# Two-layer convolution attention on eight cores: where the last chunk is summed, the order of copies, the early slots, and products of zeros at the start

## Chip, cores and metric

The kernel runs on the eight cores of one Trainium2 chip. Each core takes two of the sixteen images and does all of the work on them; the cores exchange nothing. The metric is the device time in microseconds of the slowest core.

## What is computed

For each image (64 channels, 64 x 64 pixels) there are two layers. Cut to what matters:

```python
# layer 0: attention over a 3x3 neighbourhood, 8 heads of 8 channels
q = relu(bn(conv1x1(x, wq)));  k = relu(bn(conv3x3(x, wk)));  v = bn(conv1x1(x, wv))
kp = unfold3x3(k) + (pos_h + pos_w)               # nine taps
attn = softmax over taps of sum over 8 channels of q * kp
x1 = relu(bn(sum over taps of attn * unfold3x3(v)))
# layer 1: attention of each pixel over all 4096 pixels, 32 channels
g, theta, phi = Wg x1 + bg, Wt x1 + bt, Wp x1 + bp
y = softmax(theta^T phi) g^T
out = Ww y + bw + x1
```

## The kernel before

Both images of a core lie on the partitions side by side (64 channels each). **Layer 0** goes by eight chunks of 512 pixels, and by four quarters of 1024. TensorE computes q, k and v (q_piece and kv_piece), VectorE multiplies q with k for each tap (products), TensorE sums over the channels of a head (headsums), VectorE and ScalarE make the softmax, and TensorE spreads a tap's weights over the channels of its head (spread). VectorE multiplies the spread weights with v into the ring `av` of nine slots, which gives one term for each tap of a chunk; the nine terms of a chunk have to be added up. For chunks 0 to 6 GpSimd does it, in `acc` (two buffers, one for even and one for odd chunks); for chunk 7 TensorE does, with nine products with the identity into one PSUM bank (accumulate, L577). ScalarE then makes x1 of the chunk (finish_x1).

While the last quarter runs, the projections of **layer 1** begin. TensorE projects theta and phi of a chunk (project, L61), ScalarE keeps the rounded high part in `high` (L76), VectorE the rest in `low` (L84), and SyncE copies high and low parts into `th` and `ph`, which hold high, high, low and high, low, high: three products in one matmul of 96 rows. For image 0 these are six copies of 64 KB for each chunk (copy_near), for image 1 six of 512 KB each after all chunks are there (semaphore far_in). `low` and `high` lie on the memory of `xw` and `kp`; several buffers of layer 1 (`ysb`, `sum_last`, `sums_late`) lie on that of `xw`.

Layer 1 goes by 16 blocks of 512 pixels, eight for each image. Ahead of a block, the maxima of its rows are needed, for a softmax that can't overflow. A block's maxima take 32 **slots**: TensorE makes a 128 x 512 piece of scores (L810), VectorE reduces it (reduce_slot, L963). Then VectorE makes the negated maxima (L970), TensorE transposes them to a **row** (max_row, L819), ScalarE copies the row into four more rows of `th` (L925), so that a score comes out with its maximum subtracted. In the block, 32 tiles t follow each other: the score of 128 x 512 (L898), ScalarE's exponential (L950), sums of six tiles on GpSimd (L774, L777), and weighted sums for three tiles at a time on TensorE (L844, L847). The slots for block g + 1 are made in block g, one a tile, LEAD = 8 slots ahead: eight slots of block 1 stand before block 0. Slots, rows and the two steps of a block's output share four PSUM banks, a ring; `turns` is the order in which they take a bank, written out once, and free_bank waits for the last reader of a bank (four turns before).

All queues are written out by hand in program order; an engine that waits stops everything behind it in its queue. In TensorE's the slots of block 0 come in groups of four, and after the first group projection 6 and after the second projection 7.

Of the kernel before, what the change touches and what calls it, by code (L numbers as in the profile page):

```python
# [7 lines left out]
F32 = mybir.dt.float32  # L8
# [113 lines left out]
class Both:  # L122


    def __init__(self, nc, ctx):
# [30 lines left out]
        self.low_ready = sem("low_ready")  # L156
        self.near_in = [sem(f"near_in{i}") for i in range(COPY_SEMS)]
        self.far_in = sem("far_in")
        self.w_out_mm = sem("w_out_mm")
# [22 lines left out]
def layer0_attention(nc, block, x, consts, both):  # L182
# [4 lines left out]
    with ExitStack() as ctx:  # L187
# [44 lines left out]
        ps = both.ps  # L232
        SPREAD, CONV, QBANK, ACCBANK = 3, 5, 6, 0

        weights_in = sem("weights_in")
# [257 lines left out]
        def _(pool):  # L493
# [3 lines left out]
            for n in range(CHUNKS - 1):  # L497
                for t in range(1, TAPS):
# [6 lines left out]
                    else:  # L505
# [3 lines left out]
                                            ALU.add).then_inc(av_free, 2 if t == 1 else 1)  # L509

        @block.tensor
        def _(pe):
# [70 lines left out]
            q_piece(0)  # L583
# [11 lines left out]
            for u in range(QUARTERS):  # L595
# [40 lines left out]
def layer1_attention(nc, block, out, both):  # L636
# [6 lines left out]
    with ExitStack() as ctx:  # L643
# [66 lines left out]
        def slot_after(g, t):  # L710

            n = SLOTS * (g + 1) + LEAD + t
            return n if n < SLOTS * BLOCKS else None


        ROW_AFTER = LEAD + AFTER_ROW - SLOTS

# [3 lines left out]
        turns = [("slot", n) for n in range(SLOTS)]  # L721
        for n in range(SLOTS, SLOTS + LEAD):
            turns += [("row", 0)] if n == SLOTS + ROW_AFTER + 1 else []
            turns.append(("slot", n))
        for g in range(BLOCKS):
            for t in range(MT):
                turns += [("slot", slot_after(g, t))] if slot_after(g, t) else []
                turns += [("out", g - 1)] if g >= 1 and t == AFTER_OUT else []
# [9 lines left out]
        def _(sp):  # L738
# [3 lines left out]
            for low, to, rows, source in copies(both, 1):  # L742
                sp.dma_start(to[rows, :].bitcast(F32), (both.low if low else both.high)[source, :].bitcast(F32))\
                    .then_inc(far_in, 16)
            for g in range(BLOCKS):
# [10 lines left out]
        def _(pool):  # L756
# [5 lines left out]
            for g in range(BLOCKS - 1):  # L762
                for d in range(SIXES):
# [16 lines left out]
        def _(pe):  # L780
# [19 lines left out]
            def max_slot(n):  # L800
# [5 lines left out]
                if m == CHUNKS and k == 0:  # L806
                    pe.wait_ge(far_in, 6 * 16)
                free_bank("slot", n)
# [60 lines left out]
            for c in range(CHUNKS):  # L869
                for i in range(4):  # L870
# [10 lines left out]
            for n in range(SLOTS, SLOTS + LEAD):  # L881
                if n == SLOTS + ROW_AFTER + 1:
                    max_row(0)
                max_slot(n)

            for g in range(BLOCKS):
# [4 lines left out]
                for t in range(MT):  # L891
# [8 lines left out]
                    if slot_after(g, t):  # L900
                        max_slot(slot_after(g, t))
                    if g >= 1 and t == AFTER_OUT:
# [18 lines left out]
        def _(act):  # L921
# [6 lines left out]
            def copy_sums(f):  # L928
                if f == 0:
                    act.wait_ge(near_in[(CHUNKS - 1) % COPY_SEMS], near_count(CHUNKS - 1))  # L930
                    act.wait_ge(far_in, 6 * 16)
                act.wait_ge(pv_done, STEPS * (f + 1))
# [26 lines left out]
        def _(dve):  # L959
# [60 lines left out]
            negated_maxima(0)  # L1020
            for n in range(SLOTS, SLOTS + LEAD):
                reduce_slot(n)
            dve.wait_ge(consts1_set, 5)

            for g in range(BLOCKS):
                for t in range(MT):
                    if slot_after(g, t):
                        reduce_slot(slot_after(g, t))
                    if g >= 1 and t == AFTER_LAST_SUM:
# [91 lines left out]
```

## Time and profile before

| | before |
|---|---|
| median of 3 runs | 649.6 us (649.56 to 666.09) |
| the profiled execution's own time | 650.21 us |
| its span, slowest core (core 5) | 648.4 us |
| spans of the eight cores | 644.4 to 648.4 us |
| TensorE busy | 612.5 us (94%) |
| VectorE busy | 490.1 us (76%) |
| GpSimd busy | 435.3 us (67%) |
| ScalarE busy | 323.6 us (50%) |

A span runs from a core's first instruction to its last; what lies around it belongs to the program's own time. The busy share is a mean over stages with different limits. Times in the rows are microseconds from the start of the span, on core 5. PE is TensorE, PEld its weight loads, DVE VectorE, ACT ScalarE, POOL GpSimd, SP SyncE (SPq its DMA queue). An fp32 product takes two matmul instructions, so "x6" of L577 are three products.

### The profile page before, as it was taken

Reading aid. Unit: us, or ns where it says so; the run is one execution under the profiler, and the core shown is the slowest. Engines: PE = TensorE matmul, PEld = TensorE weight load, DVE = VectorE, ACT = ScalarE, POOL = GpSimd, SP = SyncE. Lnnn points to the kernel's source line nnn. Section 1 sums busy time; section 2 is a strip of 40 time slices with the busy share of each in tenths; the row PEclk is TensorE's granted clock in tenths of the full one; section 3 lists DMA queues with packets and bytes.
Section 4 is the critical chain, followed back from the end, with each engine's and each line's share of the span. In section 5 each row is a group of like instructions: output and inputs, shape, how many; then the busy total and the mean of one; then the engine's idle time right before and its main releaser. Section 6 shows DMA issues by size and latency. Waiting matters only on the chain.

```text
span 648.4 us, 10865 instructions; the slowest of 8 cores (644.4 to 648.4 us)
## 1 busy us (share of the span) xinstructions
PE 612.5 (94%) x4164; PEld 338.6 (52%) x4164; DVE 490.1 (76%) x781; ACT 323.6 (50%) x608; POOL 435.3 (67%) x218
## 2 busy tenths in 40 slices
PE   3899979788999999999999999999999999999996
PEld 1334445356556555555655555555555655555432
DVE  2379988999798777777777777777877777777454
ACT  2131311315105656566665656656666665656763
POOL 3005647395303988989788897978989788897900
PEclk9999979899967999999999999999999999999999
DMA  8231100002482000000000000000000000000000
GB/s 171 47 76 39 40 1 2 2 2 54 106 180 52 1 1 9 10 1 10 1 10 8 2 9 1 10 0 10 9 2 9 0 9 10 1 9 1 10 8 9
DMA packets 6803, 15.04 MB, mean 23 GB/s; under 512 B 1568, under 2 KB 1568, under 8 KB 6560
## 3 DMA queue, kind: packets, MB, share of 16 engines
q1 hardware_dynamic: 6464, 14.05, 9.7%
q8 instruction: 33, 0.54, 0.3%
q10 hardware_dynamic: 288, 0.31, 0.2%
q14 instruction: 18, 0.15, 0.1%
HBM read 5.96 MB, written 2.10 MB: 12 GB/s over the span
## 4 chain that ended last, share of the span: by engine, by line
PE 85%; DVE 9%; issue 2%; ACT 2%; DMA 1%; SPq 0%; DVEq 0%; ACTq 0%
PE ps L844 25%; PE ps L898 21%; PE ps L810 19%; PE ps L532 6%; PE ps L550 2%; PE ps L856 2%; PE ps L567 2%; DVE av L397 2%; DVE tmax L963 2%; DVE prod L346 2%; PE ps L568 2%; DMA xw<-in_x 1%; PE ps L577 1%; PE ps L819 1%; PE ps L865 1%
## 5 line engine op out<-in xcount | busy, mean ns | idle before, releaser
L963 DVE TENSOR_REDUCE tmax<-ps 128x1 f32<-128x512 f32 x512 | 316.2, 683 | 93.0 <-PE ps L810 92.9
L950 ACT ACTIVATE prob<-ps 128x512 f32<-128x512 f32 x512 | 262.0, 616 | 128.7 <-PE ps L898 128.1
L898 PE MATMUL ps<-th,ph 100*128 100x512 f32 x512 | 214.0, 422 | 1.9 <-ACT prob L950 1.6
L810 PE MATMUL ps<-ph,th 96*128 96x512 f32 x512 | 210.1, 418 | 1.6 <-DVE tmax L963 1.2
L844 PE MATMUL ps<-prob,gt 128*32 128x512 f32 x1024 | 167.1, 598 | 0.0
L898 PEld LDWEIGHTS ps<-th,ph 100*128 100x128 f32 x512 | 96.9, 190 | 94.5 <-issue 63.7
L810 PEld LDWEIGHTS ps<-ph,th 96*128 96x128 f32 x512 | 100.6, 197 | 26.5 <-DVE tmax L963 6.9
L774 POOL TENSOR_TENSOR sums_early<-prob 128x1024 f32<-128x1024 f32 x30 | 71.1, 2371 | 61.6 <-DVE sum_last L977 36.6
L777 POOL TENSOR_TENSOR sums_late<-sums_late,prob 128x1024 f32<-128x1024 f32 x45 | 107.5, 2389 | 6.5
L774 POOL TENSOR_TENSOR sums_late<-prob 128x1024 f32<-128x1024 f32 x45 | 106.9, 2374 | 0.1
L777 POOL TENSOR_TENSOR sums_early<-sums_early,prob 128x1024 f32<-128x1024 f32 x30 | 71.6, 2385 | 13.9 <-ACT prob L950 11.6
L844 PEld LDWEIGHTS ps<-prob,gt 128*32 128x32 f32 x1024 | 34.8, 109 | 80.1 <-issue 47.7
L508 POOL TENSOR_TENSOR acc<-acc,av 128x512 f32<-128x512 f32 x49 | 62.4, 1273 | 11.9 <-DVE av L397 5.6
L847 PE MATMUL ps<-sums_early,ones 128*32 128x512 f32 x128 | 60.9, 598 | 0.0
L847 PE MATMUL ps<-sums_late,ones 128*32 128x512 f32 x128 | 60.7, 598 | 0.0
L508 POOL TENSOR_TENSOR acc<-av 128x512 f32<-128x512 f32 x7 | 8.9, 1274 | 76.1 <-DVE av L397 50.1
L532 PE MATMUL ps<-xw,weights_headsum 128*64 128x512 f32 x224 | 59.4, 649 | 0.2
L397 DVE TENSOR_TENSOR av<-ps,vp 128x512 f32<-128x512 f32 x72 | 46.6, 685 | 12.0 <-PE ps L568 11.0
L346 DVE SCALAR_TENSOR_TENSOR prod<-kp,pos,ps 128x1024 f32<-128x1024 f32 x36 | 45.5, 1274 | 4.2 <-PE ps L550 2.5
L567 PE MATMUL ps<-attn_hi,sel 128*128 128x128 f16 x288 | 38.9, 225 | 10.1 <-DVE attn_lo L380 8.5
L567 PEld LDWEIGHTS ps<-attn_hi,sel 128*128 128x128 f16 x288 | 28.0, 100 | 33.6 <-DVE av L397 13.1
L568 PE MATMUL ps<-attn_lo,sel 128*128 128x128 f16 x288 | 38.5, 224 | 0.0
(82 smaller groups left out, 449.7 us busy)
## 6 DMA issues: line engine op xcount, KB each, us to landing
xw<-in_x SPq DMA_DIRECT2D x16, 297.0 KB, 5.8
out_dram<-osb SPq DMA_DIRECT2D x16, 128.0 KB, 2.3
th<-kp SPq DMA_DIRECT2D x16, 64.0 KB, 2.0
ph<-kp SPq DMA_DIRECT2D x16, 64.0 KB, 2.0
th<-kp SPq DMA_DIRECT2D x2, 512.0 KB, 5.5
ph<-kp SPq DMA_DIRECT2D x2, 512.0 KB, 8.6
sel_f<-in_sel SPq DMA_DIRECT2D x1, 512.0 KB, 12.5
th<-xw SPq DMA_DIRECT2D x8, 64.0 KB, 2.0
```

What stands on the lines that cost most here:

```text
L397: nc.vector.tensor_tensor(av[:, n % AV_RING, :].rearrange("p (a b) -> p a b", b=W), ps[:, spread_bank(n), :].rearrange("p (a b) -> p a b", ...
L508: nc.gpsimd.tensor_tensor(acc[:, n % 2, :], first_term, av[:, slot, :], ALU.add).then_inc(av_free, 2 if t == 1 else 1)
L532: mm = nc.tensor.matmul(ps[C * i:C * i + C, CONV, :].rearrange("p (a b) -> p a b", b=W), wk[:, s, :] if kind == "k" else wv, xw[:, c % X_R ...
L567: nc.tensor.matmul(out, sel[:, grp, :], attn_hi[:, t, :], start=True, stop=False)
L774: nc.gpsimd.tensor_tensor(sums(d), a, b, ALU.add).then_inc(four_added, 1)
L777: nc.gpsimd.tensor_tensor(sums(d), sums(d), c, ALU.add).then_inc(six_added, 1)
L810: nc.tensor.matmul(ps[:, ring_bank("slot", n), :], th[j][0:KR, q0:q0 + P], ph[j][0:KR, (k // 4) * CH:(k // 4 + 1) * CH], start=True, stop= ...
L844: nc.tensor.matmul(ps[CI * (t % 3):CI * (t % 3) + CI, SUMS, :], gt[:, t, g // CHUNKS * CI:(g // CHUNKS + 1) * CI], prob[:, prob_slot(g, t) ...
L847: nc.tensor.matmul(ps[KR:P, SUMS, :], ones[:], z, start=(s == 0), stop=(s == STEPS - 1)).then_inc(pv_done, 1)
L898: nc.tensor.matmul(ps[:, n % SCORE_BANKS, :], ph[j][0:KR + ROWS, t * P:(t + 1) * P], th[j][0:KR + ROWS, cols], start=True, stop=True).then ...
L950: nc.scalar.activation(prob[:, prob_slot(g, t), :], ps[:, (MT * g + t) % SCORE_BANKS, :], ACT.Exp).then_inc(exp_done, 1)
L963: nc.vector.tensor_reduce(tmax[:, m % 2, k % 4, k // 4:k // 4 + 1], ps[:, ring_bank("slot", n), :], AX_X, ALU.max).then_inc(max_free, 1)
```

## The change

Four parts. (1) The terms of taps 1 to 4 of chunk 7 are added to tap 0 by GpSimd, in the buffer for odd chunks; TensorE adds taps 5 to 8 as before and then GpSimd's sum with one more product (add_pool_sum). That product stands in TensorE's queue after the first four slots of block 0, ahead of projection 6. (2) Of the six copies for image 1, the two from `low` are issued first, with the semaphore far_low_in; who only waited for the memory of `xw` to be free waits for these two. (3) Four slots of block 1 stand before block 0, not eight, and the row of block 0 stands after three of them, not seven; after the tiles 3, 9, 15 and 21 of block 0 come two slots instead of one, so that from tile 21 on the lead is eight again. (4) Before its first work, TensorE multiplies the zeros of `yn` with each other five times into a bank that is overwritten later.

```diff
+        POOL_TAPS = 5
...
+            for t in range(1, POOL_TAPS):
+                n = TAPS * (CHUNKS - 1) + t
+                pool.wait_ge(av_ready, n + 1)
+                if t == 1:
+                    pool.wait_ge(x1_ready, CHUNKS - 2)
+                    first_term = av[:, (n - 1) % AV_RING, :]
+                else:
+                    pool.wait_ge(av_free, n)
+                    first_term = acc[:, 1, :]
+                nc.gpsimd.tensor_tensor(acc[:, 1, :], first_term, av[:, n % AV_RING, :],
+                                        ALU.add).then_inc(av_free, 2 if t == 1 else 1)
...
-                if t == 0:
+                if t == POOL_TAPS:
                     pe.wait_ge(both.gt_ready, 3)
                 pe.wait_ge(av_ready, n + 1)
-                mm = nc.tensor.matmul(ps[:, ACCBANK, :], both.const["ident"], av[:, n % AV_RING, :],
-                                      start=(t == 0), stop=(t == TAPS - 1))
-                if t == TAPS - 1:
-                    mm.then_inc(last_acc_mm, 1)
-
+                nc.tensor.matmul(ps[:, ACCBANK, :], both.const["ident"], av[:, n % AV_RING, :],
+                                 start=(t == POOL_TAPS), stop=False)
+            def add_pool_sum():
+                pe.wait_ge(av_free, TAPS * (CHUNKS - 1) + POOL_TAPS)
+                nc.tensor.matmul(ps[:, ACCBANK, :], both.const["ident"], acc[:, 1, :],
+                                 start=False, stop=True).then_inc(last_acc_mm, 1)
+            pe.wait_ge(both.consts1_set, 3)
+            for _ in range(5):
+                nc.tensor.matmul(ps[:, QBANK + 1, :], both.yn[:, 0, :], both.yn[:].rearrange("p a b -> p (a b)"),
+                                 start=True, stop=True)
...
-                    if last and i >= TAPS + 3:
+                    if last and i >= TAPS + 3 + POOL_TAPS:
                         accumulate(i - TAPS - 3)
...
+        FIRST_LEAD, ROW_AT = 4, 3
+        TWO_AFTER = (3, 9, 15, 21)
+        def slots_after(g, t):
+            if g > 0:
+                slots = [SLOTS * (g + 1) + LEAD + t]
+            else:
+                first = SLOTS + FIRST_LEAD + t + sum(i < t for i in TWO_AFTER)
+                slots = range(first, first + 1 + (t in TWO_AFTER))
+            return [n for n in slots if n < SLOTS * BLOCKS]
...
             for low, to, rows, source in copies(both, 1):
+                if low:
+                    sp.dma_start(to[rows, :].bitcast(F32), both.low[source, :].bitcast(F32))\
+                        .then_inc(both.far_low_in, 16)
+            for low, to, rows, source in copies(both, 1):
+                if not low:
+                    sp.dma_start(to[rows, :].bitcast(F32), both.high[source, :].bitcast(F32)).then_inc(far_in, 16)
...
-                        pool.wait_ge(far_in, 6 * 16)
+                        pool.wait_ge(both.far_low_in, 2 * 16)
...
                 if c == 0:
+                    both.add_pool_sum()
+                if c == 0:
                     pe.wait_ge(low_ready, 5)
                     project(nc, pe, both, 6)
```

## Rows read from the trace of the kernel before

**Rows 1.** The page, part 4: who makes up the chain that ended last:

```profile
PE 85%; DVE 9%; issue 2%; ACT 2%; DMA 1%; SPq 0%; DVEq 0%; ACTq 0%
```

**Rows 2.** The same chain of core 5, first 26 us: start, length, what:

```profile
1.57 8.78 DMA xw<-in_x
...
10.48 1.97 PE ps L518 x4
...
12.46 6.85 PE ps L532 x24
...
19.30 0.86 PE ps L518 x4
...
20.27 5.39 PE ps L532 x24
```

**Rows 3.** Timeline, start and length, idle before and its end in brackets: POOL, PE:

```profile
1.07 0.52 POOL L175 MEMSET yn<- 128x512 f32 x1
...
28.03 0.64 PE L550 MATMUL ps<-prod,weights_headsum 128*32 128x128 f32 x16 [2.03 <-DVE prod L346]
```

**Rows 4.** Core 5 by stretches: each engine's busy time, granted clock, DMA share, GB/s:

```profile
30.00:32.00 2.00, 2.00 (x16) 0.49 (x16) 1.46 (x2) 0.00 (x0) 0.00 (x0) 0.50 0.03 8
...
182.00:184.00 2.00, 1.94 (x6) 0.79 (x4) 2.00 (x5) 0.00 (x0) 0.00 (x0) 0.75 0.41 103
...
200.00:202.00 2.00, 2.00 (x6) 1.57 (x5) 1.75 (x3) 1.23 (x4) 0.00 (x0) 0.50 0.00 0
```

**Rows 5.** The chain of core 5 from the last taps to block 0:

```profile
163.26 0.91 PE ps L577 x2
...
170.07 2.63 PE ps L577 x6
...
172.97 2.48 DVE tmax L963 x4
...
175.46 0.66 DVE xw L84
...
197.02 0.91 PE ps L819 x4
...
198.59 0.80 PE ps L898
```

**Rows 6.** Timeline of POOL: the last sums of layer 0, then block 0:

```profile
157.12 8.35 POOL L508 TENSOR_TENSOR acc<-acc,av 128x512 f32<-128x512 f32 x6
...
175.94 3.51 POOL L758 MEMSET ph<- 4x4096 f32 x1 [10.47 <-ACT xb L438]
...
214.17 2.39 POOL L774 TENSOR_TENSOR sums_late<-prob 128x1024 f32<-128x1024 f32 x1
```

**Rows 7.** Timeline of DVE, then one row each of PE and ACT, hand-over:

```profile
162.75 1.28 DVE L397 TENSOR_TENSOR av<-ps,vp 128x512 f32<-128x512 f32 x2
...
170.10 0.69 DVE L397 TENSOR_TENSOR av<-ps,vp 128x512 f32<-128x512 f32 x1 [0.67 <-PE ps L568]
...
193.89 0.19 DVE L970 TENSOR_REDUCE nmax<-tmax 128x4 f32<-128x32 f32 x1
...
194.28 4.88 DVE L963 TENSOR_REDUCE tmax<-ps 128x1 f32<-128x512 f32 x8 [0.20 <-PE ps L810]
...
173.47 1.02 PE L61 MATMUL ps<-xb,consts 128*128 128x512 f32 x2
...
174.53 0.69 ACT L76 ACTIVATE kp<-ps,consts 128x512 fp32r<-128x512 f32 x1 [8.21 <-PE ps L61]
```

**Rows 8.** Timeline of PE in block 0:

```profile
199.19 0.63 PE L810 MATMUL ps<-ph,th 96*128 96x512 f32 x1
...
199.62 0.63 PE L898 MATMUL ps<-th,ph 100*128 100x512 f32 x1
...
204.41 0.40 PE L810 MATMUL ps<-ph,th 96*128 96x512 f32 x1
...
204.65 0.40 PE L898 MATMUL ps<-th,ph 100*128 100x512 f32 x1
```

More of the change, by code:

```diff
@@ L157, in __init__ @@
         self.near_in = [sem(f"near_in{i}") for i in range(COPY_SEMS)]
+        self.far_low_in = sem("far_low_in")
         self.far_in = sem("far_in")
@@ L573, in accumulate @@
                 n = TAPS * (CHUNKS - 1) + t
-                if t == 0:
+                if t == POOL_TAPS:
                     pe.wait_ge(both.gt_ready, 3)
                 pe.wait_ge(av_ready, n + 1)
-                mm = nc.tensor.matmul(ps[:, ACCBANK, :], both.const["ident"], av[:, n % AV_RING, :],
-                                      start=(t == 0), stop=(t == TAPS - 1))
-                if t == TAPS - 1:
-                    mm.then_inc(last_acc_mm, 1)
+                nc.tensor.matmul(ps[:, ACCBANK, :], both.const["ident"], av[:, n % AV_RING, :],
[4 more added lines that the diff above has]
+                                 start=False, stop=True).then_inc(last_acc_mm, 1)
+            both.add_pool_sum = add_pool_sum
+            pe.wait_ge(both.consts1_set, 3)
+            for _ in range(5):
+                nc.tensor.matmul(ps[:, QBANK + 1, :], both.yn[:, 0, :], both.yn[:].rearrange("p a b -> p (a b)"),
+                                 start=True, stop=True)
             pe.wait_ge(weights_in, 16)
@@ L707, in layer1_attention @@
         LEAD = 8
+        FIRST_LEAD, ROW_AT = 4, 3
+        TWO_AFTER = (3, 9, 15, 21)
         AFTER_NMAX, AFTER_ROW, AFTER_ROW_COPY = SLOTS - 1 - LEAD, 30, 30
[L710 to L716, printed above, removed]
+        def slots_after(g, t):
[5 more added lines that the diff above has]
+            return [n for n in slots if n < SLOTS * BLOCKS]
         def prob_slot(g, t):
@@ L721, in layer1_attention @@
         turns = [("slot", n) for n in range(SLOTS)]
-        for n in range(SLOTS, SLOTS + LEAD):
-            turns += [("row", 0)] if n == SLOTS + ROW_AFTER + 1 else []
+        for n in range(SLOTS, SLOTS + FIRST_LEAD):
+            turns += [("row", 0)] if n == SLOTS + ROW_AT else []
             turns.append(("slot", n))
+        turns += [("row", 0)] if ROW_AT >= FIRST_LEAD else []
         for g in range(BLOCKS):
             for t in range(MT):
-                turns += [("slot", slot_after(g, t))] if slot_after(g, t) else []
+                turns += [("slot", n) for n in slots_after(g, t)]
                 turns += [("out", g - 1)] if g >= 1 and t == AFTER_OUT else []
@@ L742, in _ @@
             for low, to, rows, source in copies(both, 1):
-                sp.dma_start(to[rows, :].bitcast(F32), (both.low if low else both.high)[source, :].bitcast(F32))\
-                    .then_inc(far_in, 16)
+                if low:
[4 more added lines that the diff above has]
+                    sp.dma_start(to[rows, :].bitcast(F32), both.high[source, :].bitcast(F32)).then_inc(far_in, 16)
             for g in range(BLOCKS):
@@ L806, in max_slot @@
                 if m == CHUNKS and k == 0:
-                    pe.wait_ge(far_in, 6 * 16)
+                    pe.wait_ge(both.far_low_in, 2 * 16)
+                    pe.wait_ge(far_in, 4 * 16)
                 free_bank("slot", n)
@@ L880, in _ @@
                     project(nc, pe, both, 7)
-            for n in range(SLOTS, SLOTS + LEAD):
-                if n == SLOTS + ROW_AFTER + 1:
+            for n in range(SLOTS, SLOTS + FIRST_LEAD):
+                if n == SLOTS + ROW_AT:
                     max_row(0)
                 max_slot(n)
+            if ROW_AT >= FIRST_LEAD:
+                max_row(0)
             for g in range(BLOCKS):
@@ L899, in _ @@
                                      th[j][0:KR + ROWS, cols], start=True, stop=True).then_inc(score_mm, 1)
-                    if slot_after(g, t):
-                        max_slot(slot_after(g, t))
+                    for n in slots_after(g, t):
+                        max_slot(n)
                     if g >= 1 and t == AFTER_OUT:
@@ L930, in copy_sums @@
                     act.wait_ge(near_in[(CHUNKS - 1) % COPY_SEMS], near_count(CHUNKS - 1))
-                    act.wait_ge(far_in, 6 * 16)
+                    act.wait_ge(both.far_low_in, 2 * 16)
                 act.wait_ge(pv_done, STEPS * (f + 1))
@@ L1020, in _ @@
             negated_maxima(0)
-            for n in range(SLOTS, SLOTS + LEAD):
+            for n in range(SLOTS, SLOTS + FIRST_LEAD):
                 reduce_slot(n)
@@ L1026, in _ @@
                 for t in range(MT):
-                    if slot_after(g, t):
-                        reduce_slot(slot_after(g, t))
+                    for n in slots_after(g, t):
+                        reduce_slot(n)
                     if g >= 1 and t == AFTER_LAST_SUM:
```

## Prediction, made before the change was run

> **What bounds the kernel now.** I read the cores first: spans lie between 644.4 and 648.4 us, and core 5, whose profile is shown, is the slowest. The chain that ended last is TensorE for 85% and VectorE for 9% [rows 1], so the questions are where TensorE is slow or waits, and where VectorE paces it. The change touches nothing of blocks 1 to 15, so I read the chain only up to the first score of block 0 at 198.59 [rows 5]. The profiled execution took 650.2 us, its span 648.4, so 1.8 us lie around it; the median of the runs is 649.6, so I take what the terms save off 649.6 for the forecast (off 650.2 it is the same sum 0.6 higher). Four stretches matter.
>
> Start: TensorE waits for the first image rows until 10.48, since DMA is the chain until then. The first four projections take 1.97 us and the first 24 convolution matmuls 6.85; the same forms a little later take 0.86 and 5.39 [rows 2]. So TensorE begins at half rate, though the granted clock of the windows gives no lower level there, and loses 1.11 + 1.46 = 2.57 us, which means some 5.1 us of running at half rate.
>
> Last two chunks of layer 0: from 163.26 to 170.07 five steps of 1.36 us follow each other, a spread (a tap's attention weights multiplied onto all channels) and an accumulation of 0.91 on TensorE, while VectorE's tap waits 0.67 us for each spread [rows 5, 7]. A tap that needn't wait takes 0.64 (two in 1.28) [rows 7].
>
> Hand-over: VectorE's 32 maxima of block 0 run from 172.97 without a gap worth naming to the negated maxima at 193.89, then eight early slots of block 1 follow from 194.28 at 0.61 each; TensorE's transposed row of maxima comes only at 197.02, the first score 1.57 later [rows 5, 7]. VectorE is the bound there, and the granted clock falls to 0.50, that is 1.2 of 2.4 GHz, after this waiting [rows 4].
>
> Block 0: TensorE has a score and a slot in turn, 0.43 apart at the lower clock and 0.24 at the full one [rows 8]. It runs without gaps, so work added here costs its length.
>
> **Zeros multiplied at first.** Five products of zeros are issued as soon as GpSimd has cleared the zero tile, at 1.59 us [rows 3]. One is a full fp32 product like an accumulation, so 0.91 at full rate [rows 5] and about 1.8 at half. If the half-rate time is again 5.1 us from the first matmul, 2.8 of them run in it and 2.2 more take 2.0 us: they end at about 1.7 + 5.1 + 2.0 = 8.8. The data come at 10.48, so the zeros delay nothing and TensorE idles 1.7 us. Even all five at half rate end at 10.8, 0.3 late. If the clock holds through this idle time, the 2.57 us come back; the second chunk's image isn't what is late next, since its rows are ahead of the third and fourth chunk's and of the constants in the queue. Bounds: a loss of 0.3 (all five at half rate and nothing gained) to a gain of 2.57. The nearest row on idle time is the 2.03 us before the first head sums, after which the clock was at 0.50 [rows 3, 4]; 1.7 is shorter, so I take 2.57 and keep the fall as a rival.
>
> **The last chunk's sum.** Taps 0 to 4 go to GpSimd, taps 5 to 8 stay on TensorE, and one more product adds GpSimd's sum. Off TensorE go five accumulations, on it comes one. The last four taps then come 0.64 apart instead of 1.36, which saves 4 x 0.72 = 2.9; accumulation 5 still stands ahead of the last spread and gives about 0.4 back. So the first maxima come 2.5 earlier, near 170.5. GpSimd finishes chunk 6 at 157.12 + 8.35 = 165.47 with 1.39 per add, then it was idle until 175.94 [rows 6]: four adds end at 171.05. The new wait for them is in TensorE's queue behind the first four slots, which end at about 173.47 - 2.5 = 171.0 [rows 7], so it waits some 0.1 us, and its product takes 0.91. Queued behind it are projection 6, ScalarE's high part and VectorE's low part: projection 6 starts at 172.0 instead of 173.47, the high part at 173.1 instead of 174.53 [rows 7], the low part at 174.0 instead of 175.46 [rows 5]. VectorE, ready at 172.95, idles one microsecond there, and from then on it is the bound as before. Gain 1.45. Bounds: 2.5, if projection 6 weren't held up; a loss of 2.4, if each add took the 2.39 of the larger add in block 0 [rows 6] (sum at 175.0, projection 6 at 175.9). The adds of the same size just before are the nearest row, so 1.45 stands. The Trainium skill (GPSIMD Engine Reference, section Engine selection) puts elementwise sums on VectorE, as GpSimd is about half as fast with two inputs. Rows 6 and 7 show such a ratio (1.39 against 0.64); on VectorE the four adds would lengthen the engine that paces this stretch by 2.6 us and turn the 1.45 into a loss, on GpSimd they fill idle time.
>
> TensorE also idles more in 170 to 180, so its clock may fall one step of the maxima earlier than the 182 to 184 of now [rows 4]. Slots with a projection between them then fall behind VectorE's 0.61; I take 0.3 off for it.
>
> **Half the early slots inside block 0.** Four slots, not eight, come ahead of block 0, and the row stands after three of them. Its bank was last read by a reduction: now by the fourth early slot's, which ends at 194.28 + 4 x 0.61 = 196.72; then by the last one of block 0's maxima, done before 193.89 [rows 7]. What is late next is the negated maxima, at 194.08. The row moves from 197.02 to 194.2 or so, the first score with it: 2.7 gained. The four slots return as double slots at tiles 3, 9, 15 and 21 of block 0: one at the low clock, 0.43, three at 0.24, together 1.15 [rows 8]. VectorE has 36 x 0.61 = 22 us of reductions where a block takes some 28 ((648.4 - 198.59) / 16), so it isn't the bound over the block, but may be for some tiles. Net 1.55. Bounds: 2.7 (the slots lie in waits) and 0.3 (each costs VectorE's 0.61, 2.44 in all).
>
> **Low parts first.** The same six copies in another order, with a semaphore of their own for two. Copies were over before 200 to 202, when DMA was at 0.00 [rows 4]; the first wait that the new order relieves is GpSimd's third sum, at 214.17 [rows 6]. Zero, with nothing to gain or lose: first needs of the others come seven blocks later.
>
> **Sum.** 2.57 + 1.45 + 1.55 - 0.3 = 5.3 us: 649.6 becomes 644.3 (650.2 becomes 644.9).
>
> **Rivals.** (1) The clock falls again between the zeros and the data, or soon after. For it: the row with 2.03 us idle. Against it: 1.7 is shorter, and TensorE has just been dense. The Trainium skill (TensorE: Matmul & The Clock Gate, HAM oscillation) describes bursts that each begin at half rate because of waits between them; rows 3 and 4 agree with it for one wait. The zeros' gain is then 0 to 1: 646.4 at 0.5.
> (2) The double slots cost VectorE's price, since the ring has four banks and TensorE issues in order: 644.3 + 1.3 = 645.6. For it: scores and slots at 0.48 a pair are already faster than 0.61. Against it: weighted sums between them let VectorE catch up.
> (3) The sum of GpSimd is late and TensorE's queue stands: at 2.39 an add 644.3 + 1.45 + 2.4 = 648.2. Against it: 1.39 in the six adds before.
> (4) Slower than before: with five accumulations gone, TensorE waits for VectorE in the last taps, and the clock falls there as it does later in the hand-over. If it is at 0.50 from about 161 on, the last six spreads take 0.9 each (5.4), four accumulations 7.2 at 1.8, four slots 1.7, GpSimd's product 1.8, projection 6 2.0: projection 6 ends near 179.7, not 174.5, the low part some 5.2 late. With 2.57 + 1.55 gained elsewhere: 649.6 + 1.1 = 650.7. It decides against the change from a fall before about 162; one at 168 still leaves a gain. Against it: spreads and projections kept the clock full in the same mix before.
> (5) The later stages of layer 0 shift against the clock's changes: each half-rate stretch met or missed there costs or gives about 1 to 1.5 us, by the 2.57 at the start and the length of the stretch; this widens the range, and two missed ones on top of 644.3 make 641.5.
>
> **How the numbers follow.** Forecast (643 to 645.5) 0.50, rival 1 0.17, rival 2 0.12, rival 3 0.05, rival 4 0.05, rival 5 to the fast side 0.11. The range 641.0 to 648.0 takes in all but rivals 3 and 4 and a little of the rest, about 1 in 10 to 2 in 10 left out. Two per cent, 13 us, is about what a measurement of this kernel can tell from no change; no case reaches it, so faster 0.02, same 0.96, slower 0.02.
>
> **What would show it.** Zeros: products of zeros from 1.7 to about 9, then four first projections in 0.86 to 1.0 and 24 convolution matmuls in about 5.4. Sum: four GpSimd adds ending near 171 minus what the start gained, and a VectorE wait of about 1 us ahead of the first low part in the hand-over. Slots: row of maxima right after the negated maxima, 36 reductions in block 0, its length up by 1.1. Copies: nothing moves. Wrong it is if the first matmuls still run at half rate, if TensorE waits over 0.5 us ahead of GpSimd's product, or if block 0 grows by over 2 us.

## The result, and the profile after

The changed kernel takes 644.7 us (median of four runs, 644.4 to 646.5) against 649.6 for the kernel before in the same comparison: a ratio of 0.9932, 95% interval 0.991 to 0.9955. The forecast was 644.3, with a range of 641.0 to 648.0. Runs in which the cores of one die ran longer at a lower granted clock are left out of this and every comparison below, which leaves two runs and no interval to the kernel with the early slots alone.

The profiled execution took 644.7 us, its span 642.9; core 4 is now the slowest. Who makes up the chain that ended last has not changed from [rows 1]:

```profile
PE 85%; DVE 9%; issue 2%; ACT 2%; DMA 1%; SPq 0%; DVEq 0%; ACTq 0%
```

So the shares of the whole span tell nothing here, and the stages must be read one by one. The chain of core 4, first 18 us, against [rows 2]: the first projections take 1.08 instead of 1.97, the first 24 convolution matmuls 5.15 instead of 6.85.

```profile
1.56 9.00 DMA xw<-in_x
...
10.70 1.08 PE ps L532 x4
11.78 5.15 PE ps L546 x24
```

TensorE's timeline (start, length, in brackets the idle time before and what ended it) shows why: five products of zeros, ten instructions, end at 8.54, and then it idles 2.15 us. The wait that [rows 3] showed ahead of the first head sums is still there, with the same 2.03:

```profile
1.65 6.89 PE L604 MATMUL ps<-yn 128*128 128x512 f32 x10 [1.65 <-POOL yn L176]
...
10.70 1.08 PE L532 MATMUL ps<-xw,weights_headsum 128*64 128x512 f32 x4 [2.15 <-DMA xw<-in_x]
...
25.65 0.65 PE L564 MATMUL ps<-prod,weights_headsum 128*32 128x128 f32 x16 [2.03 <-DVE prod L348]
```

The same wait has the same consequence as in [rows 4]. Core 4 by stretches (busy time of TensorE, its weight loads, VectorE, ScalarE, GpSimd; granted clock; DMA share; GB/s): the clock is 0.50 just behind the first head sums. It is at 1.00 behind the last taps, in 168 to 170, falls in 176 to 178, and full rate is back between 196 and 198:

```profile
28.00:30.00 2.00, 2.00 (x20) 0.60 (x16) 1.08 (x1) 0.00 (x0) 0.00 (x0) 0.50 0.00 0
...
168.00:170.00 2.00, 2.00 (x8) 0.98 (x6) 2.00 (x4) 0.00 (x0) 0.43 (x1) 1.00 0.42 99
...
176.00:178.00 2.00, 2.00 (x10) 1.75 (x10) 2.00 (x5) 0.00 (x0) 0.00 (x0) 0.76 0.47 112
...
196.00:198.00 2.00, 2.00 (x7) 1.54 (x6) 1.88 (x4) 1.21 (x3) 0.00 (x0) 0.62 0.64 131
...
198.00:200.00 2.00, 2.00 (x10) 1.62 (x9) 2.00 (x4) 2.00 (x4) 1.90 (x1) 1.00 0.00 0
```

The chain of core 4 from the last taps to block 0, against [rows 5]: three accumulations (L591), four slots (L844), GpSimd's sum (L597), projection 6 (L61), the high part (L76) and the low part (L84) stand end to end, and the row of maxima (L853) starts at 190.09 with the first score (L936) 1.74 later.

```profile
165.08 2.63 PE ps L591 x6
167.71 0.94 PE ps L844 x4
168.65 0.97 PE ps L597 x2
169.61 0.87 PE ps L61 x2
...
170.51 0.69 ACT kp L76
171.23 0.75 DVE xw L84
...
190.09 1.08 PE ps L853 x4
...
191.83 0.80 PE ps L936
```

GpSimd's timeline, against [rows 6]: its four adds end at 168.44, 0.2 us before TensorE comes to them (its slots end at 168.65). VectorE's, against [rows 7]: four taps in 2.48 without a wait, a new idle time of 0.76 ahead of the low part, and the negated maxima at 189.76.

```profile
162.94 1.27 POOL L522 TENSOR_TENSOR acc<-av 128x512 f32<-128x512 f32 x1
164.36 4.08 POOL L522 TENSOR_TENSOR acc<-acc,av 128x512 f32<-128x512 f32 x3
```

```profile
162.10 2.48 DVE L399 TENSOR_TENSOR av<-ps,vp 128x512 f32<-128x512 f32 x4
...
167.99 2.48 DVE L1001 TENSOR_REDUCE tmax<-ps 128x1 f32<-128x512 f32 x4 [2.18 <-PE ps L844]
171.23 0.75 DVE L84 SCALAR_TENSOR_TENSOR xw<-ps,consts,kp 128x512 fp32r<-128x512 f32 x1 [0.76 <-ACT kp L76]
...
189.76 0.19 DVE L1008 TENSOR_REDUCE nmax<-tmax 128x4 f32<-128x32 f32 x1
```

TensorE in block 0, against [rows 8]: a double slot at the lower clock, 0.85 ahead of the score behind it, and a later score at the full one.

```profile
194.99 1.05 PE L844 MATMUL ps<-ph,th 96*128 96x512 f32 x2
195.84 0.63 PE L936 MATMUL ps<-th,ph 100*128 100x512 f32 x1
...
199.66 0.40 PE L936 MATMUL ps<-th,ph 100*128 100x512 f32 x1
```

From such start times each core's span can be cut into stages: start of the first projections; of the first tap product; of the first softmax maxima; of the fourth quarter's; of the first maximum of block 0; of the first low part behind it; of the negated maxima; of the row; of the first score; end. Lengths in us, the slowest core of either kernel:

| stage, up to | before, core 5 | after, core 4 | difference | forecast |
|---|---|---|---|---|
| first projections (data land) | 10.48 | 10.70 | +0.22 | 0 |
| first tap product | 16.12 | 13.52 | -2.60 | -2.57 |
| first softmax maxima | 15.70 | 15.71 | 0 | 0 |
| fourth quarter's maxima | 101.09 | 100.97 | -0.12 | 0 |
| first maximum of block 0 | 29.58 | 27.09 | -2.49 | -2.5 |
| first low part | 2.40 | 3.24 | +0.84 | +1.05 |
| negated maxima | 18.52 | 18.53 | +0.01 | +0.3 |
| row of maxima | 2.93 | 0.33 | -2.60 | -2.7 |
| first score | 1.77 | 1.74 | -0.03 | 0 |
| end | 449.81 | 451.07 | +1.26 | +1.15 |

The sum is -5.51, the difference of the spans. It exceeds the 4.9 between the medians by 0.6, as the profiled execution of the kernel before took 650.2, 0.6 above its median. From core to core the data land between 8.8 and 10.7 us, and the first softmax maxima come 14.1 or 15.7 us after the first product. Differences of less than a microsecond between two kernels are therefore read from the stages below, the medians beside them. The clock in the hand-over, on all eight cores: before, it falls 9.6 to 10.1 us after the first maximum of block 0 and full rate is back 4.4 to 4.9 us after the first score; now 8.8 to 9.1 and 5.5 to 5.7. In both kernels it stays at 0.50 for 20.5 us; the first score comes 1.8 us sooner after the first maximum, the fall only 0.9, so that more of the half rate lies in block 0.

### The profile page after: what moved, and what is told of

Same layout as the page of the kernel before. It is cut to its first block, busy times and chain, and to the rows that moved or that the text cites. A ratio compares the mean times of both kernels' runs of the same rounds, so it can differ in the third digit from the quotient of the medians.

```text
span 642.9 us, 10877 instructions; the slowest of 8 cores (639.1 to 642.9 us)
## 1 busy us (share of the span) xinstructions
PE 612.4 (95%) x4166; PEld 339.5 (53%) x4166; DVE 489.1 (76%) x781; ACT 324.0 (50%) x608; POOL 440.3 (68%) x222
## 4 chain that ended last, share of the span: by engine, by line
PE 85%; DVE 9%; issue 2%; ACT 2%; DMA 1%; SPq 0%; DVEq 0%; ACTq 0%
PE ps L878 25%; PE ps L936 22%; PE ps L844 19%; PE ps L546 6%; PE ps L564 2%; PE ps L890 2%; DVE av L399 2%; PE ps L581 2%; DVE prod L348 2%; PE ps L582 1%; DMA xw<-in_x 1%; DVE tmax L1001 1%; PE ps L853 1%; PE ps L69 1%; PE ps L899 1%
## 5 line engine op out<-in xcount | busy, mean ns | idle before, releaser
L936 PE MATMUL ps<-th,ph 100*128 100x512 f32 x512 | 213.8, 422 | 1.8 <-ACT prob L988 1.6
L844 PE MATMUL ps<-ph,th 96*128 96x512 f32 x512 | 208.7, 416 | 1.0 <-DVE tmax L1001 0.9
L936 PEld LDWEIGHTS ps<-th,ph 100*128 100x128 f32 x512 | 97.1, 191 | 94.1 <-issue 63.7
L844 PEld LDWEIGHTS ps<-ph,th 96*128 96x128 f32 x512 | 100.7, 197 | 24.2 <-DVE tmax L1001 4.5
L546 PE MATMUL ps<-xw,weights_headsum 128*64 128x512 f32 x224 | 57.7, 631 | 0.2
```

The source lines that it names most:

```text
L546: mm = nc.tensor.matmul(ps[C * i:C * i + C, CONV, :].rearrange("p (a b) -> p a b", b=W), wk[:, s, :] if kind == "k" else wv, xw[:, c % X_R ...
L844: nc.tensor.matmul(ps[:, ring_bank("slot", n), :], th[j][0:KR, q0:q0 + P], ph[j][0:KR, (k // 4) * CH:(k // 4 + 1) * CH], start=True, stop= ...
```

## The experiments

Twelve kernels ran. The first four each do one part of the change alone. Theory: the terms of the sum are separate and have the sizes forecast. The rivals are those of the prediction.

### Zeros alone

```diff
+            pe.wait_ge(both.consts1_set, 3)
+            for _ in range(5):
+                nc.tensor.matmul(ps[:, QBANK + 1, :], both.yn[:, 0, :], both.yn[:].rearrange("p a b -> p (a b)"),
+                                 start=True, stop=True)
```

> Of the four parts only the products of zeros. Theory (each part gains in its own stretch, and the gains add): the first four projections and 24 convolution matmuls lose their half rate, all later stages keep their length, so 2.6 us less than the kernel before, about 647.0. Rival (the gain at the start is given back, since the clock falls elsewhere in layer 0 for a longer time): within 0.7 us of the kernel before.

646.7 us against 649.6: 0.996 (0.9945 to 0.9975), so -2.9. From data to first tap product seven cores take 13.53, as in the changed kernel, where the kernel before takes 14.95 to 16.46. The eighth, core 0, takes 15.23. Its TensorE timeline shows the rival in the act: the zeros end at 7.61, TensorE idles 2.54, the first projections still run at 1.08, but the 24 convolution matmuls take 7.04 instead of the 5.35 of core 1.

```profile
1.66 5.95 PE L584 MATMUL ps<-yn 128*128 128x512 f32 x10 [1.66 <-POOL yn L175]
10.15 1.08 PE L518 MATMUL ps<-xw,weights_headsum 128*64 128x512 f32 x4 [2.54 <-DMA xw<-in_x]
11.03 7.04 PE L532 MATMUL ps<-xw,weights_headsum 128*64 128x512 f32 x24
```

The gain is shown, and that the wait behind the zeros can take it away; on the slowest core of this run and of the changed kernel it did not.

### The shared sum alone

```diff
+        POOL_TAPS = 5
...
+            for t in range(1, POOL_TAPS):
...
-                                      start=(t == 0), stop=(t == TAPS - 1))
+                                 start=(t == POOL_TAPS), stop=False)
...
+                if c == 0:
+                    both.add_pool_sum()
```

> Only the last chunk's sum shared by GpSimd and TensorE. Theory: the first maxima 2.5 us earlier, then VectorE idle for 0.8 us ahead of the first low part of the hand-over, so 1.7 us less than before, about 647.9. Rival (the hand-over is bound by the copies and GpSimd's sum, not by VectorE): the first score moves by less than 0.5 us, 649.2 or more.

648.85 us against 649.57, ten runs: 0.9991 (0.9981 to 1.0), so -0.7 and not -1.7. Up to the first low part the stages are those of the changed kernel on every core (27.1 and 3.26), so 1.65 is won there. But the last stage has grown from 449.5-449.9 to 450.4-450.8. In the stretches of core 4, whose first score comes at 196.67, the clock falls in 178 to 180 and is not back before 203, 6.5 us after that score:

```profile
178.00:180.00 2.00, 2.00 (x10) 1.75 (x11) 2.00 (x4) 0.00 (x0) 0.00 (x0) 0.82 0.46 110
...
202.00:204.00 2.00, 2.00 (x8) 1.60 (x7) 1.68 (x4) 1.55 (x4) 1.49 (x1) 0.70 0.00 0
```

On all cores it falls 8.8 to 9.1 us after the first maximum and is back 6.2 to 6.5 us after the first score, 1.6 to 1.8 later than before. A score with its slot takes 0.86 at half rate and 0.48 at full rate [rows 8], so a microsecond more at half rate costs 0.44 where TensorE is the bound, here 0.7 to 0.8 by this estimate: most of the 0.9. The starts of the scores show it directly. On core 5 of both kernels tile 5 starts 4.44 us after tile 0, still at half rate. Tile 8 starts 6.78 after it (below) where it took 6.06 (204.65 in [rows 8] against 198.59 in [rows 5]), and tile 31 still stands 0.72 behind.

```profile
195.08 0.80 PE L919 MATMUL ps<-th,ph 100*128 100x512 f32 x1 [0.25 <-ACT th L946]
...
201.86 0.40 PE L919 MATMUL ps<-th,ph 100*128 100x512 f32 x1
```

TensorE, given less to do, loses its clock 0.9 us sooner, has it back later, and pays for that inside block 0. The half rate also lasts longer here, 23.9 us where it is 20.5 before and in the whole change; why, no run shows.

### The early slots alone

```diff
+        FIRST_LEAD, ROW_AT = 4, 3
+        TWO_AFTER = (3, 9, 15, 21)
```

with the loops of slots that go with them.

> Only half of the early slots moved into block 0. Theory: the first score 2.6 us earlier against the negated maxima, block 0 longer by 1.3, so 1.4 us less than before, about 648.2. Rival (the moved slots cost VectorE's 0.61 each in block 0): block 0 longer by 2.4, 649.4.

647.40 and 648.06 us against 649.57, so about -1.8. The row stands 0.33 behind the negated maxima on every core instead of 2.93, the last stage takes 450.8 to 451.1, on the mean of the cores 1.2 more. The theory stands. But here full rate is back 3.6 to 4.0 us after the first score, 1.0 sooner than before. By the distances from score to score on core 5 that gives 0.6 back, at tiles 5 and 6, and the double slots themselves cost about 1.8, more than the 1.15 forecast and less than VectorE's 2.44. Of the 1.8, 0.8 lies at tiles 10 to 12, where after the double slot the scores come 0.6 apart, VectorE's pace.

### The order of the copies alone

```diff
-                sp.dma_start(to[rows, :].bitcast(F32), (both.low if low else both.high)[source, :].bitcast(F32))\
-                    .then_inc(far_in, 16)
+                if low:
+                    sp.dma_start(to[rows, :].bitcast(F32), both.low[source, :].bitcast(F32))\
+                        .then_inc(both.far_low_in, 16)
```

> Only the order of the six large copies and the semaphore of its own for the low parts. Theory: no wait that this relieves stands on the path, within 0.3 us of the kernel before. Rival (GpSimd's third sum of block 0 or the first copy of sums waits for all six copies now and then): 0.5 to 1.5 us less.

649.50 us against 649.57, ten runs: 0.9999 (0.999 to 1.0009). Nothing, as forecast. On one core of this kernel and one of that with zeros alone, full rate is back only 5.5 us after the first score; their last stage takes 450.4 to 450.5, that of the other fourteen 449.5 to 449.8. So the late clock costs this without the shared sum too. The four single gains add up to 2.9 + 0.7 + 1.8 + 0.1 = 5.5 where the whole change gave 4.9. The next four experiments alter one thing in the changed kernel.

### Two products of zeros instead of five

```diff
-            for _ in range(5):
+            for _ in range(2):
```

> All four parts, but two products of zeros instead of five: they end near 5.1, and TensorE idles some 5 us until the data come. Theory (the gain at the start is the clock that the zeros raise and that has to hold until the data come): the first projections run at half rate again, 2 to 2.6 us more than the changed kernel, about 647. Rival (any early matmul is enough, as for a cost of the first instructions): as fast as the changed kernel, 644.7.

646.0 us against 649.3 (0.9949, 0.9933 to 0.9966), 1.6 more than the changed kernel in its own comparison. Data to first tap product is back at 15.0 to 16.4 on all cores. Core 5: two products take 3.78, so both run at half rate; TensorE then idles 4.61 and begins at 1.97 again, as in [rows 2].

```profile
1.65 3.78 PE L604 MATMUL ps<-yn 128*128 128x512 f32 x4 [1.65 <-POOL yn L176]
10.04 1.97 PE L532 MATMUL ps<-xw,weights_headsum 128*64 128x512 f32 x4 [4.61 <-DMA xw<-in_x]
```

So it isn't having run something that brings the gain. Two products fail in two ways. On cores 0, 1, 4, 6 and 7 the granted clock falls to 0.50 at 8.4 to 9.4 us: it had risen and was lost in the wait. On cores 2, 3 and 5 no such fall is shown, and their first matmuls run at half rate all the same, so there it may never have risen. Over the nine kernels with five zeros at the start, 72 starts of cores, four fell back to half rate: behind 2.43, 2.47, 2.54 and 3.08 us of idle time. Two others held behind 2.50 and 2.61, and so did all with less than 2.43. The Trainium skill (TensorE: Matmul & The Clock Gate, section What's actually happening) says that one kernel's number of matmuls at the low rate differs from run to run; the trace agrees that alike starts differ: data to first tap product took 14.95 to 16.46 on the cores of the kernel before, and waits of 2.4 to 2.6 go either way.

### Seven taps on GpSimd

```diff
-        POOL_TAPS = 5
+        POOL_TAPS = 7
```

> All four parts, but GpSimd adds taps 0 to 6 and TensorE only 7 and 8. Theory (TensorE's queue stands behind the product that adds GpSimd's sum, with projection 6 and VectorE's low part behind it): GpSimd ends 2.8 us later, projection 6 starts about 2.8 us later, the time grows by 2 to 2.8 us to about 647. Rival (the fewer products on TensorE are worth it, and nothing waits for the sum): 0.5 to 1 us less than the changed kernel.

648.2 us against 649.3, nine runs: 0.9984 (0.9974 to 0.9994), so 3.7 of the 4.9 are lost. The first maximum comes one microsecond sooner (26.05 instead of 27.09), but the first low part 8.88 after it instead of 3.24. Core 4, TensorE and then VectorE:

```profile
170.58 2.08 PE L597 MATMUL ps<-acc,consts 128*128 128x512 f32 x2 [3.69 <-POOL acc L522]
172.45 1.91 PE L61 MATMUL ps<-xb,consts 128*128 128x512 f32 x2
```

```profile
175.12 0.75 DVE L84 SCALAR_TENSOR_TENSOR xw<-ps,consts,kp 128x512 fp32r<-128x512 f32 x1 [6.39 <-ACT kp L76]
```

This is the wait of rival 3: TensorE stands 3.69 us in front of GpSimd's sum, and everything queued behind it with it. The clock adds to the price: after that wait the product and the projection take 2.08 and 1.91 instead of 1.13 and 1.02. VectorE idles 6.39. With five taps the same queue has no wait at all.

### The row early, all eight slots left ahead of block 0

```diff
-        FIRST_LEAD, ROW_AT = 4, 3
-        TWO_AFTER = (3, 9, 15, 21)
+        FIRST_LEAD, ROW_AT = 8, 3
+        TWO_AFTER = ()
```

> All four parts, but all eight early slots stay ahead of block 0; only the row of maxima moves, behind the third of them. This parts the row's place from the moved slots. Theory (the row's place is what moves the first score, and four more slots ahead of it run at VectorE's 0.61 and give most of that back): the first score 1.5 to 2.4 us later than in the changed kernel, block 0 shorter by 1.3, in all 0.2 to 1.1 us more than the changed kernel. Rival (the place of the row does it all): 1.3 us less than the changed kernel.

643.5 us against 649.3: 0.991 (0.9895 to 0.9924). The theory, by which the moved slots are part of the gain, falls. The row stands at 0.33 here too; the first score comes 3.45 behind it instead of 1.74, and the last stage takes 449.1 to 449.3 instead of 451.05 to 451.24. Row to end is 452.5 to 452.7 against 452.8 to 453.0. What gains is the row's place; moving four slots cost a little more than it gave, 0.3 by the stages. The rest of the 1.2 between the medians lies outside this stretch and is not explained here. Core 5, TensorE: row and five slots without a wait, then the first score.

```profile
189.59 1.06 PE L853 MATMUL ps<-consts,nmax 128*100 128x128 f32 x4 [0.19 <-DVE nmax L1008]
190.40 2.84 PE L844 MATMUL ps<-ph,th 96*128 96x512 f32 x5
193.04 0.63 PE L936 MATMUL ps<-th,ph 100*128 100x512 f32 x1
```

### Projection 6 ahead of GpSimd's sum

```diff
-                if c == 0:
-                    both.add_pool_sum()
                 if c == 0:
                     pe.wait_ge(low_ready, 5)
                     project(nc, pe, both, 6)
+                    both.add_pool_sum()
```

> All four parts, but projection 6 stands ahead of the product that adds GpSimd's sum. Theory (VectorE's idle 0.76 us ahead of the first low part is projection 6 waiting behind that product): the low part comes 0.75 us earlier, 0.6 to 0.8 us less than the changed kernel, about 644.0. Rival (the last chunk's x1, then later by the projection's 0.9 us, becomes what VectorE waits for): no change.

643.4 us against 649.3: 0.9907 (0.9891 to 0.9924). The idle time of VectorE ahead of the low part is gone and that stage is 2.41 again instead of 3.24. Core 3, VectorE: the low part (L84) follows the first four maxima without a wait.

```profile
167.20 2.48 DVE L1000 TENSOR_REDUCE tmax<-ps 128x1 f32<-128x512 f32 x4 [2.17 <-PE ps L844]
169.60 0.74 DVE L84 SCALAR_TENSOR_TENSOR xw<-ps,consts,kp 128x512 fp32r<-128x512 f32 x1
```

That is 0.83 by the stage, and 0.2 to 0.3 go back at the end (451.25 to 451.5): the first score comes sooner, the clock does not, and full rate is back 6.2 to 6.6 us after it. A smaller exchange of the kind seen with the sum alone.

### Products of zeros beside the maxima of block 0

From here on the question is what the waits of TensorE cost, and whether zeros can fill them. To the changed kernel (GpSimd's sum still ahead of projection 6) this one adds a wait for the low part of projection 6, whose bank the zeros take, and, after each slot from chunk 2 on, a small product of zeros into that bank:

```diff
+            def keep_busy():
+                nc.tensor.matmul(ps[:, SUMS, 0:P], yn[:, 0, :], yn[:, 1, :], start=True, stop=True)
...
+                if c == 2:
+                    pe.wait_ge(low_ready, 7)
...
+                    if c >= 2:
+                        keep_busy()
```

> All four parts, and after each slot of block 0 from the ninth on one small product of zeros (128 columns) on TensorE, so that it doesn't idle while VectorE paces the hand-over. Theory (the waiting lets the clock fall at about 9 us into the hand-over, and the first 5.6 us of block 0 then run at half rate): the clock stays at 1.00, the row takes 0.5 less, block 0 begins at full rate, 1.5 to 3 us less than the changed kernel, less than the full 2.8 where VectorE's 0.61 a slot takes over as the bound. Rival (the small products don't hold the clock, and at half rate a slot with one takes longer than 0.61): 3 to 6 us more than the changed kernel.

643.8 us against 649.5: 0.9909 (0.9892 to 0.9925), 0.9 less than the changed kernel in its comparison where 1.5 to 3 was expected. The clock held at 1.00 through the maxima on all cores, but on cores 3, 5, 6 and 7 it fell about half a microsecond ahead of the first score. Where it held (core 2), the last stage takes 449.9 to 450.4; where it fell (core 5), 451.1 to 451.6, and these cores set the time. The first stretches of block 0 on the two cores:

```profile
190.00:192.00 2.00, 2.00 (x10) 1.39 (x9) 2.00 (x4) 1.74 (x4) 0.00 (x0) 1.00 0.85 172
192.00:194.00 2.00, 2.00 (x8) 0.89 (x6) 2.00 (x5) 1.89 (x4) 0.25 (x1) 1.00 1.01 217
```

```profile
190.00:192.00 2.00, 1.90 (x4) 1.36 (x5) 1.94 (x5) 1.11 (x2) 0.00 (x0) 0.56 1.29 262
192.00:194.00 2.00, 2.00 (x6) 1.59 (x5) 1.75 (x3) 1.23 (x4) 0.00 (x0) 0.50 0.72 147
```

Where TensorE has its full rate, VectorE's 0.60 a slot becomes the bound: on core 2 the scores of tiles 5 to 9 come 0.60 apart, where TensorE alone takes 0.48. That is why holding it gives less than the half-rate time suggested.

### Products of zeros ahead of the first head sums

```diff
             pe.wait_ge(both.w_out_ready, 1)
+            for _ in range(2):
+                nc.tensor.matmul(ps[:, SPREAD, :], both.yn[:, 0, :], both.yn[:].rearrange("p a b -> p (a b)"),
+                                 start=True, stop=True)
```

> All four parts, and two more products of zeros in TensorE's 2.03 us of idle time ahead of the first head sums. Theory (on a part of the cores the clock falls after this idle time, which makes the stretch from the first tap product to the first maxima of the softmax 15.7 us instead of 14.1): 14.1 on all eight cores, and 1 to 1.6 us less than the changed kernel. Rival (the fall only moves to the next wait, and the later stages take it back): the stretch is 14.1, the time within 0.5 us of the changed kernel.

643.0 us against 649.5: 0.99 (0.9885 to 0.9915), 1.7 less than the changed kernel in its comparison. The first tap product to the first softmax maxima takes 14.3 on all eight cores, where it took 15.7 on four and 14.1 on four. Core 3: the two products fill the wait down to 0.32, and the eight convolution matmuls behind the head sums take 1.94, where they took 2.94 before on core 5 and 3.09 after on core 4.

```profile
23.13 1.98 PE L616 MATMUL ps<-yn 128*128 128x512 f32 x4 [0.32 <-DVE consts L327]
25.05 0.65 PE L564 MATMUL ps<-prod,weights_headsum 128*32 128x128 f32 x16
25.62 1.94 PE L546 MATMUL ps<-xw,weights_headsum 128*64 128x512 f32 x8
```

So the 2.03 us of [rows 3] do cause the 0.50 of [rows 4], on the cores where the clock falls: without the wait there is no fall on any. The Trainium skill (TensorE: Matmul & The Clock Gate, section HAM oscillation — how this bites in real kernels) says that a burst of matmuls behind a wait begins at the lower clock again; the trace agrees with it here, on four cores of eight in the changed kernel.

### Projection first and the row early

The edits of the two kernels above together.

> All four parts with projection 6 ahead of the product that adds GpSimd's sum, and with all eight early slots ahead of block 0 (the row of maxima behind the third). Theory (the two edits lie in different stretches and add): 0.85 less from the low part and 0.3 to 1.2 from block 0, 642.3 to 643.5. Rival (block 0 then begins so much earlier that its half-rate time grows by what was gained): 643.4, as with the projection alone.

643.4 us against 649.5: 0.9907 (0.9892 to 0.9922). As the rival had it, the two don't add up: row to end takes 453.07 on average against 453.13 with the projection first alone, and the median is the same 643.4. In both the clock falls 8.7 to 9.1 us after the first maximum; what is taken out ahead of it moves the first score, not the time at which full rate is back.

### All waits filled

Projection first, the zeros ahead of the first head sums, and the small products beside the maxima, now also behind the early slots and three ahead of the row, so that TensorE doesn't wait there either; the double slots go to tiles 14, 17, 20 and 22.

```diff
-        TWO_AFTER = (3, 9, 15, 21)
+        TWO_AFTER = (14, 17, 20, 22)
...
+            for _ in range(3):
+                keep_busy()
```

> The changed kernel with every edit that gained: projection 6 first, two products of zeros ahead of the first head sums, small products of zeros after the slots of the hand-over, now also after the early slots and three ahead of the row of maxima, and the four double slots at tiles 14, 17, 20 and 22, where weighted sums leave VectorE time, instead of 3, 9, 15 and 21. Theory (the gains lie in different stretches and add; the clock now holds into block 0, whose first tiles then go at VectorE's 0.61): 0.85 + 1.4 + 1.5 + 0.5 us less than the changed kernel, 640 to 641.5. Rival (the clock falls at the beginning of block 0 all the same on the slowest core): the hand-over gains nothing, 642 to 643.

640.7 us against 649.3: 0.9867 (0.9851 to 0.9884), the best of all, 3.7 less than the changed kernel in its comparison. The negated maxima come after 18.25 instead of 18.53, the row 0.58 behind them instead of 0.33, the first score 1.28 behind the row, the last stage takes 449.6 to 449.95. What each of the added edits gives here isn't parted. The clock is at 1.00 into block 0, here on core 5 around its first score at 189.67:

```profile
188.00:190.00 2.00, 1.79 (x11) 1.23 (x11) 1.78 (x4) 0.59 (x1) 0.00 (x0) 1.00 0.65 131
190.00:192.00 2.00, 2.00 (x10) 1.62 (x9) 2.00 (x5) 1.79 (x4) 0.00 (x0) 1.00 1.26 258
```

The slowest core of this profile, core 5, is one of the four whose start fell back (3.08 us between zeros and data, 15.23 instead of 13.53). The profiled execution took 642.1; the other three, at 640.6 to 640.7, set the median.

## Why the prediction was right or wrong

**Zeros: right in size, but the reason for the clock to hold failed.** Forecast 2.57, measured 2.60 by the stage and 2.9 by the kernel that has nothing else. The zeros ended at 8.54, not 8.8, and the wait behind them was 2.15, not 1.7. I had argued from 1.7 being shorter than the 2.03 us behind which the clock was at 0.50; 2.15 is longer, and the clock held all the same. That was luck in the argument: the runs show that starts hold up to 2.4 us and go either way from there. Rival 1 is real but rare: four starts of 72, none of them in the changed kernel's profile.

**The last chunk's sum: right where it was costed, one term missing.** The first maxima 2.49 sooner (2.5 forecast), VectorE's wait of 0.76 (one microsecond forecast), no wait of TensorE for GpSimd (0.1 forecast): 1.65 where I had 1.45. The wait came out 0.2 shorter because the low part follows the start of the high part by 0.72 (170.51 and 171.23). The 0.93 that I took from the rows before was VectorE's own work: its first four maxima ended at 172.97 + 2.48 = 175.45 there, so that the low part waited for them and not for ScalarE. Rival 3 did not occur, and the kernel with seven taps shows what it costs when it does.

The step that failed is the next one: "Slots with a projection between them then fall behind VectorE's 0.61; I take 0.3 off for it." The clock did fall sooner, by some 0.9 us after the first maximum, but the maxima did not slow down (18.52 and 18.53): inside the hand-over nothing was lost. The cost came later. Full rate is back some 0.9 us later after the first score, so that block 0 runs that much longer at half rate. In the whole change this costs little: on core 4 tile 6 comes 0.85 after tile 5 where it took 0.68 on core 5 before, 0.17. With the sum alone full rate is 1.7 us later, and the longer block takes 0.9 of the 1.65. I had looked for the price where the clock falls, and it is paid where TensorE next is the bound. Rival 4 named the right mechanism at the wrong place: behind the last taps the clock was still at 1.00. (Its terms add up to 18.1 us, which from 161 ends at 179.1 and not 179.7; the rival's time would have been 650.1.)

**Half the early slots: the total right, the reasons only in part.** Row 2.60 sooner (2.7 forecast), last stage 1.26 longer on the two slowest cores and 1.4 on the mean of all eight (1.15 forecast). On core 4 the scores behind the four double slots come 0.43, 0.23, 0.23 and 0.24 later than behind single ones, 1.13 together: the price and the place of it were right here. Where full rate returns sooner they cost about 1.8, as VectorE's 0.60 is then the bound for some tiles: between the 1.15 and rival 2's 2.44. But the gain is the row's place alone. I put the four slots and the row behind three of them into one step, though what frees the row's bank hangs on the row's place only; leaving all eight ahead of block 0 with the row after three gives as much or a little more. The prediction took two edits for one and never asked which of them won.

**Low parts first: right**, zero within 0.1%. **Rival 5** did not show on the slowest cores, whose stages of layer 0 moved by 0 and -0.12. Over all eight, the stretch to the first softmax maxima took 15.7 on six cores before and on four after, so a part of the spread between cores and executions is of its kind.

By the spans the change gave 5.51 where the steps add up to 5.27. The low part (0.2), the 0.3 not lost inside the hand-over and 0.1 in the quarters of layer 0 came on top; the later data (0.2), the row (0.1) and block 0 (0.1) went off. What I can't settle is the half microsecond between spans and medians: executions of one kernel differ by as much.

## What to carry to other kernels

Where TensorE starts at half rate or a wait drops its clock, products of zeros that end shortly before the data can get it back, and there must be enough of them: two instead of five brought nothing. Work taken off TensorE where it idles can give back part of what it gained, here 0.9 of 1.65, as its clock falls sooner and the bill comes in the next stage in which it is the bound; so read the granted clock over both stages. When a step is late because it stands behind other work in an in-order queue, move the step and try it alone before moving the work: here the small row ahead of five slots gained as much as moving four slots with it, and the projection ahead of the sum took VectorE's new wait away. Together they gained no more than the projection alone.

## What the runs showed of the hardware that was not expected

A wait of 2.43 us at the start dropped the clock on one core, and one of 2.61 left it up on another. A full clock on TensorE was held by small products: with a 128x128 product of zeros after each slot the granted clock stayed at 1.00 through the maxima, where slots alone let it fall to 0.50. On four of eight cores it then fell about half a microsecond ahead of the first score. And a full clock in block 0 was worth less than the half-rate time it removed, as VectorE's 0.60 a slot then became the bound of the first tiles.
